# A fused vision-transformer kernel: the rows of the first two expert pair tiles come from an early reload plus one-hot products, filler products go, and the orders of work are planned anew

## What was changed

The first two pair tiles (experts 0 to 3, 64 rows each) are no longer transposed from the full reload. After the stores of the first six token tiles have landed, SyncE loads the normed half of those two tiles' rows (task `xl`), and the stores of tiles 6 to 9 wait for that load. For tiles 6 to 9 ScalarE builds one-hot rows (1 where a token's slot equals the column number, by Abs and Relu), and TensorE multiplies the tile's normed rows with them (task `hot`) into two PSUM accumulators that also take the transposed early rows by products with the identity. ScalarE copies these accumulators to `xeT` before it waits for the ten stores. The 29 unread products are gone; the first two passes' `first_half` stand back to back, and the first late tile is turned after them. VectorE writes the slots of tiles 6 to 9 as floats first and copies them to integers. All weights in `GOAL` are different, so the order of tasks on every engine changes up to the router.

```diff
 PIECES = 6
+SENT = 6
...
-GOAL = {"exp": 461.9, "z": -51.1, "xs": 148.7, "tabs": 161.6, "cs": 128.5, "bs": -12.9, "asum": 199.0, "qs": 24.3, "fB": 247.2,
-        "fW": 104.3, "wo": 164.7, "bo": 81.2, "tok": -8.8, "tokn": 79.2, "lns0": 132.8, "lnt0": 77.3, "qk0": -158.1, "v": 69.8,
-        "km": -187.1, "s": -11.9, "pt": 86.7, "pv": 10.9, "ot": 27.6, "proj": 117.5, "lns1": -170.4, "lnt1": -29.5, "ffn": 64.8,
-        "ffnr": 223.7, "lns2": 87.9, "lnt2": 53.6, "qk1": 154.3, "lns3": -5.8, "lnt3": 35.9, "log": 92.0, "cnt": 104.9, "scat": -94.1,
-        "w": 467.8}
+GOAL = {"exp": 177.8, "z": -27.7, "xs": 69.5, "tabs": -86.8, "cs": -3987.2, "bs": 138.5, "asum": 189.6, "qs": -27.4, "fB": 393.8,
+        "fW": 6.4, "wo": 476.0, "bo": -192.9, "tok": -49.9, "tokn": 304.9, "lns0": 426.1, "lnt0": 63.8, "qk0": -2285.7, "v": 67.8,
+        "km": -182.6, "s": -18.5, "pt": 82.7, "pv": 16.3, "ot": 93.9, "proj": 88.1, "lns1": -3984.5, "lnt1": 119.9, "ffn": 116.2,
+        "ffnr": 951.4, "lns2": 142.6, "lnt2": -34.0, "qk1": 145.8, "lns3": -2466.2, "lnt3": 2.8, "log": 117.0, "cnt": 51.7,
+        "scat": 553.0, "w": 519.8, "xl": 324.3, "hot": 760.8}
...
-        step("pool", "scat", 0, t, ("act", "exp", 0, t), ("dve", "cnt", 0, t), ("sp", "z", 0, PIECES - 1))
+        step("pool", "scat", 0, t, ("act", "exp", 0, t), ("dve", "cnt", 0, t), ("sp", "xl", 0, 0) if t >= SENT else ("sp", "z", 0, PIECES - 1))
+        if t >= SENT:
+            step("act", "hot", 0, t, ("dve", "cnt", 0, t))
+            step("pe", "hot", 0, t, ("act", "hot", 0, t), *([("dve", "pv", 1, PAIRS - 1), ("act", "pt", 1, PAIRS - 1)] if t == SENT else []), *([("sp", "xl", 0, 0)] if t == TILES - 1 else []))
...
+    step("sp", "xl", 0, 0, ("pool", "scat", 0, SENT - 1), ("pe", "s", 1, PAIRS - 1))
...
+        slotrow = sb("slotrow", [128, 2 * 128])
+        slotf = sb("slotf", [TROWS, TILES])
+        hot = sb("hot", [TROWS, TILES - SENT, 2 * 128])
...
+        Xp = [Op, PTp]
...
+                if kind == "xl":
+                    sp.wait_ge(s_full, 2 * PAIRS)
+                    sp.wait_ge(scattered, 16 * SENT)
+                    for p in range(2):
+                        sp.dma_start(xe[:, pair_tile(p), DIM:2 * DIM], xbuf[128 * p:128 * p + 128, DIM:2 * DIM]).then_inc(xn_here, 16)
+                    continue
...
                 if kind == "a1":
+                    sp.dma_start(slotrow[:, :], k["k_slot"][0, :].partition_broadcast(128)).then_inc(l_slot, 16)
...
-            for t in range(0, XTILES, 2):
+            sp.wait_ge(pair_turned, 2)
+            for t in (4, 0, 2, 6, 8, 10):
                 sp.dma_start(xe[:, t, :], xbuf[128 * xrow[t]:128 * xrow[t] + 128, :]).then_inc(xe_loaded[t], 16)
...
+                    if n >= SENT:
+                        pool.wait_ge(xn_here, 32)
...
+                elif kind == "hot":
+
+                    if n == SENT:
+                        pe.wait_ge(on_ready, 2 * PAIRS)
+                        pe.wait_ge(pt_ready, 2 * PAIRS)
+                    pe.wait_ge(hot_ready, n - SENT + 1)
+                    r = rows(n)
+                    if n == TILES - 1:
+                        pe.wait_ge(xn_here, 32)
+                    for p in range(2):
+                        if n == TILES - 1:
+                            for kc in range(KC):
+                                mm(Xp[p][:, kc * 128:(kc + 1) * 128], xe[:, pair_tile(p), DIM + kc * 128:DIM + kc * 128 + 128], ident, is_transpose=True,
+                                   start=False, stop=False, skip_group_check=True)
+                        for kc in range(KC):
+                            ins = mm(Xp[p][:, kc * 128:(kc + 1) * 128], xnd[0:r, n, kc * 128:kc * 128 + 128], hot[0:r, n - SENT, p * 128:(p + 1) * 128],
+                                     start=n == SENT and kc == 0, stop=n == TILES - 1, skip_group_check=True)
+                        if n == TILES - 1:
+                            ins.then_inc(pair_turned, 1)
...
-            pe.wait_ge(p_ready, 2 * PAIRS)
-            for n in range(29):
-                mm(Sp[:, n % 2, 0:128], ones[:, :], ident[:, :], start=True, stop=True)
             for use in last_uses:
                 emptied(pe, use)
-            turn(Yp[0], pair_tile(0)).then_inc(pair_turned, 1)
-            first_half(0)
-            turn(Yp[1], pair_tile(1)).then_inc(pair_turned, 1)
-            turn(Yp[0], late_tile(0)).then_inc(late_turned, 1)
             for g in range(EXP // 4):
-                if g:
-                    first_half(3 * g)
+                first_half(3 * g)
                 first_half(3 * g + 1)
+                if g == 0:
+                    turn(Yp[0], late_tile(0)).then_inc(late_turned, 1)
                 turn_hidden(3 * g)
...
+                elif kind == "hot":
+                    r = rows(n)
+                    if n == SENT:
+                        act.wait_ge(l_slot, 16)
+                    act.wait_ge(slotf_ready, n - SENT + 1)
+                    link(eng.activation(hot[0:r, n - SENT, :], slotrow[0:r, :], ACT.Abs, scale=-1.0, bias=slotf[0:r, n:n + 1]))
+                    eng.activation(hot[0:r, n - SENT, :], hot[0:r, n - SENT, :], ACT.Relu, scale=-1.0, bias=1.0).then_inc(hot_ready, 1)
...
-            act.wait_ge(scattered, 16 * TILES)
-            for t in range(1, XTILES, 2):
-                act.dma_start(xe[:, t, :], xbuf[128 * xrow[t]:128 * xrow[t] + 128, :]).then_inc(xe_loaded[t], 16)
...
+            for p in range(2):
+                act.wait_ge(pair_turned, p + 1)
+                take_pair(Xp[p], p, 1)
+            act.wait_ge(scattered, 16 * TILES)
+            for t in range(1, XTILES, 2):
+                act.dma_start(xe[:, t, :], xbuf[128 * xrow[t]:128 * xrow[t] + 128, :]).then_inc(xe_loaded[t], 16)
...
-            act.wait_ge(pair_turned, 1)
-            take_pair(Yp[0], 0, 1)
-            stage(0)
-            act.wait_ge(pair_turned, 2)
-            take_pair(Yp[1], 1, 1)
             for g in range(EXP // 4):
-                if g:
-                    stage(3 * g)
+                stage(3 * g)
...
+                    if n >= SENT:
+                        eng.scalar_tensor_tensor(out=slotf[0:r, n:n + 1], in0=late[0:r, :], scalar=drop[0:r, :], in1=pos[0:r, q, 1:2],
+                                                 op0=ALU.add, op1=ALU.add).then_inc(slotf_ready, 1)
+                        dve.wait_ge(slotf_ready, n - SENT + 1)
+                        eng.tensor_copy(sloti[0:r, n:n + 1], slotf[0:r, n:n + 1]).then_inc(slots_ready, 1)
+                    else:
...
-            stage(0)
-            take_late(Yp[0], 0)
             for g in range(EXP // 4):
-                if g:
-                    stage(3 * g)
+                stage(3 * g)
                 stage(3 * g + 1)
+                if g == 0:
+                    take_late(Yp[0], 0)
```

More of the change, by code:

```diff
@@ L109, in constants @@
     turn = (np.arange(SEQ - 1 + TROWS)[None, :] % SEQ == np.arange(SEQ)[:, None]).astype(np.float32)
-    return {"k_turn": turn, "k_tab": tab, "k_mask": mask.astype(mybir.dt.np(BF16)), "k_empty": empty.reshape(128, -1)}
+    return {"k_slot": np.arange(2 * 128, dtype=np.float32)[None, :], "k_turn": turn, "k_tab": tab, "k_mask": mask.astype(mybir.dt.np(BF16)), "k_empty": empty.reshape(128, -1)}
 def score_order(w):
@@ L211 @@
 PAIR, TILE, LAYER, EAGER = 6.86, 7.45, 114.2, 1000
-GOAL = {"exp": 461.9, "z": -51.1, "xs": 148.7, "tabs": 161.6, "cs": 128.5, "bs": -12.9, "asum": 199.0, "qs": 24.3, "fB": 247.2,
[4 rows of a table removed]
+GOAL = {"exp": 177.8, "z": -27.7, "xs": 69.5, "tabs": -86.8, "cs": -3987.2, "bs": 138.5, "asum": 189.6, "qs": -27.4, "fB": 393.8,
[4 rows of a table added]
 COST = {"pe": {"tb": 1.6, "cs": 0.5, "bs": 4.3, "qs": 0.3, "fB": 1.75, "fW": 1.75, "bo": 0.9, "tok": 2.6, "lnt": 0.23, "qk": 3.47, "v": 0.88, "s0": 0.68, "s1": 0.58,
-               "pt": 0.53, "pv": 0.56, "ot": 0.19, "proj": 0.88, "ffn": 0.88, "log": 0.78, "cnt": 0.25},
+               "pt": 0.53, "pv": 0.56, "ot": 0.19, "proj": 0.88, "ffn": 0.88, "log": 0.78, "cnt": 0.25, "hot": 0.9},
         "dve": {"cw": 2.9, "cs": 2.75, "bs": 0.45, "qs": 0.6, "qz": 1.38, "wo": 1.1, "bo": 0.36, "tok": 1.1, "tokn": 1.03, "lns": 0.58, "s": 1.55,
@@ L223 @@
         "pool": {"tabs": 6.0, "xs": 0.85, "tok": 1.13, "lns": 1.22, "km": 1.2, "lnx": 0.75, "scat": 1.9},
-        "act": {"xs": 2.14, "asum": 2.2, "lnx": 0.52, "fB": 0.5, "fW": 0.5, "lnt": 0.27, "qk0": 0.95, "qk1": 2.0, "v": 0.3, "s": 0.63, "pt": 0.46, "ot": 0.2, "ffn": 0.33, "log": 0.25, "exp": 0.65},
-        "sp": {"v": 6.78, "a1": 0.8, "z": 0.6, "w": 0.7, "b2": 3.4}}
+        "act": {"xs": 2.14, "asum": 2.2, "lnx": 0.52, "fB": 0.5, "fW": 0.5, "lnt": 0.27, "qk0": 0.95, "qk1": 2.0, "v": 0.3, "s": 0.63, "pt": 0.46, "ot": 0.2, "ffn": 0.33, "log": 0.25, "exp": 0.65, "hot": 0.85},
+        "sp": {"v": 6.78, "a1": 0.8, "z": 0.6, "w": 0.7, "b2": 3.4, "xl": 5.0}}
 MODE, SWITCH = {"s": 1, "pv": 2}, 0.09
@@ L348, in wanted @@
         return GOAL["wo"]
```

(13 more changed lines are left out.)

## The program it belongs to

```python
def _L1_ffn_ref(x, Wg, bg, W1, b1, W2, b2):          # the last stage of the network
    xf = x.reshape(-1, d)                            # layer-normed rows of 32 images x 38 tokens
    cap = -(-n_tok // n_exp)                         # 1216 tokens, 16 experts: 76
    score = jax.nn.softmax(xf @ Wg + bg, axis=-1)
    gate = jnp.max(score, axis=-1)
    idx = jnp.argmax(score, axis=-1)
    onehot = jax.nn.one_hot(idx, n_exp, dtype=jnp.int32)
    pos = jnp.sum((jnp.cumsum(onehot, axis=0) - 1) * onehot, axis=-1)
    keep = pos < cap
    safe_pos = jnp.where(keep, pos, cap - 1)
    buf = jnp.zeros((n_exp, cap, d), x.dtype).at[idx, safe_pos].add(jnp.where(keep[:, None], xf, 0.0))
    h = jax.nn.relu(jnp.einsum('ecd,edh->ech', buf, W1) + b1[:, None, :])
    y = jnp.einsum('ech,ehd->ecd', h, W2) + b2[:, None, :]
    out = y[idx, safe_pos] * gate[:, None]
    return jnp.where(keep[:, None], out, 0.0).reshape(x.shape)

h = _L0_tok_ref(...)                                 # patches to tokens
h = concat(cls_tok, h)
h = h + _L0_attn_ref(_layernorm(h), ...)             # causal, quantized weights
h = h + _L0_ffn_ref(_layernorm(h), ...)              # three products and a tanh
h = h + _L1_attn_ref(_layernorm(h), ...)
h = h + _L1_ffn_ref(_layernorm(h), ...)              # routed to one of 16 experts
```

## Baseline

| | |
|---|---|
| median of 3 runs | 342.17 us (341.18 to 342.19) |
| profiled execution, first to last instruction | 338.5 us |
| PE busy | 321.4 us, 95% of the span |
| PEld / DVE / ACT / POOL busy | 235.2 / 193.6 / 172.0 / 132.2 us |
| mean granted TensorE clock | 0.982 |

### One profiled run, no edit

How to read it: one execution, slowest core, us unless ns; L and a number is a source line. 1 busy time by engine, 2 the same in 40 slices (tenths; PEclk the granted TensorE clock), 3 DMA queues, 4 the chain that set the end, 5 groups by cost and what they waited for, 6 DMA issues and landing times.

```text
span 338.5 us, 8877 instructions
## 1 busy us (share of the span) xinstructions
PE 321.4 (95%) x3254; PEld 235.2 (69%) x3254; DVE 193.6 (57%) x525; ACT 172.0 (51%) x485; POOL 132.2 (39%) x245
## 2 busy tenths in 40 slices
PE   4988999999999999999999999889999999999993
PEld 3877768888888788887888888785464464464461
DVE  4467999546558957676675998821261351351350
ACT  0869925565457765566766574601450450450440
POOL 1166887624428643654834626530002012012012
PEclk9999999999999999999999999859999999999998
DMA  7999900000000071317001118939999998974300
GB/s 228 411 396 410 424 37 24 25 14 24 25 17 19 18 252 26 137 26 251 23 20 54 50 44 264 386 109 383 380 393 367 351 395 307 353 288 146 113 10 13
DMA packets 38234, 61.05 MB, mean 180 GB/s; under 512 B 10591, under 2 KB 29000, under 8 KB 37840
## 3 DMA queue, kind: packets, MB, share of 16 engines
q1 hardware_dynamic: 33912, 51.14, 42.9%
q10 hardware_dynamic: 2632, 7.10, 5.5%
q0 software_dynamic: 1648, 2.24, 1.9%
HBM read 54.21 MB, written 8.48 MB: 185 GB/s over the span
## 4 chain that ended last, share of the span: by engine, by line
PE 83%; DVE 5%; ACT 4%; POOL 3%; issue 2%; DMA 1%; DVEq 0%; POOLq 0%
PE bank L1106 13%; PE bank L1073 13%; PE bank L959 9%; PE bank L1012 6%; PE bank L1028 5%; PE bank L999 5%; PE bank L989 5%; PE bank L970 5%; PE bank L1084 4%; PE bank L1035 3%; PE bank L1112 3%; PE bank L944 3%; PE bank L1018 2%; PE bank L893 1%; POOL rs L826 1%
## 5 line engine op out<-in xcount | busy, mean ns | idle before, releaser
L860 POOL DMA_INDIRECT out<-mid,idx x12 | 11.7, 978 | 98.5 <-DVE mid L1488 98.5
L841 POOL TENSOR_TENSOR mid<-mid,tab 128x608 f32<-128x608 f32 x32 | 38.5, 1209 | 25.7 <-PE bank L989 14.1
L1106 PE MATMUL bank<-early,mid 128*64 128x256 f32 (+1 forms) x448 | 43.7, 381 | 0.0
L1392 DVE TENSOR_REDUCE mx<-bank 102x16 f32<-102x608 f32 x32 | 25.1, 784 | 30.0 <-PE bank L989 29.8
L1269 ACT ACTIVATE mid<-bank,cols 128x64 f32<-128x64 f32 (+1 forms) x128 | 25.9, 333 | 25.1 <-PE bank L1084 25.1
L1073 PE MATMUL bank<-early,mid 128*64 128x512 f32 (+1 forms) x192 | 36.2, 596 | 0.7 <-ACT mid L1252 0.7
L1106 PEld LDWEIGHTS bank<-early,mid 128*64 128x64 f32 (+1 forms) x448 | 25.3, 123 | 15.8 <-issue 2.9
L959 PE MATMUL bank<-xnT,attn 128*128 128x256 f32 (+1 forms) x160 | 34.9, 371 | 0.7 <-DVE attn L1347 0.7
L959 PEld LDWEIGHTS bank<-xnT,attn 128*128 128x128 f32 x160 | 29.0, 190 | 4.4 <-issue 1.3
L826 POOL TENSOR_TENSOR rs<-rs,mhalf 128x1 f32<-128x1 f32 (+2 forms) x50 | 29.8, 596 | 4.2
L825 POOL TENSOR_SCALAR rs<-mv 128x1 f32<-128x1 f32 (+2 forms) x50 | 12.2, 243 | 40.3 <-DVE mv L1307 38.6
(11 more groups left out here) (154 smaller groups left out, 631.6 us busy)
## 6 DMA issues: line engine op xcount, KB each, us to landing
early<-in_w SPq DMA_DIRECT2D x52, 512.0 KB, 7.8
expert_in<-k_empty SPq DMA_DIRECT2D x6, 514.0 KB, 26.5
early<-in_xf SPq DMA_DIRECT2D x4, 768.0 KB, 16.2
early<-in_xt ACTq DMA_DIRECT2D x4, 768.0 KB, 23.0
xnT<-in_w SPq DMA_DIRECT2D x4, 512.0 KB, 7.9
tokens<-in_w SPq DMA_DIRECT2D x4, 512.0 KB, 8.9
attn<-in_w SPq DMA_DIRECT2D x4, 512.0 KB, 8.8
mid<-expert_in SPq DMA_DIRECT2D x6, 257.0 KB, 6.5
```

The costliest lines, as they stand in the source:

```text
L841: eng.tensor_tensor(km[:, n % 2], bc(kT[:, :, n * PCOLS:(n + 1) * PCOLS], 2, 4), bc(bc(quarterm[:, :], 2, PCOLS), 1, KC), ALU.mult).then_i ...
L1106: ins = mm(Yp[m % 2][a * width:(a + 1) * width, 0:DIM], hT[:, m % 2, c, a * width:(a + 1) * width], w2s[e % W2_SLOTS][:, c, :], start=c == ...
L1392: link(eng.tensor_reduce(mxv, sv, AX.X, ALU.max))
```

## Forecast, written ahead of the run

TensorE was taken to bound the kernel up to the router, then a store-reload round trip. Gains of 5.3 and 0.7 us, less 2 us of half clock, left 4.0: 342.2 to 338.2 us, 8 in 10 between 334.5 and 341.5.

## Timing with the edit

Change in run time: +0.52%.

The changed kernel takes 342.51 us (median of 20 runs, 341.24 to 346.09) against 341.04 us (339.80 to 342.81) of the kernel before in the same runs. The ratio is 1.0052, 95% interval 1.0032 to 1.0071: slower by 0.5%. The profiled executions have spans of 339.9 and 338.5 us, a difference of 1.4 us.

A forecast was written before the change was run, and what follows sets the result against it.

The forecast's parts named there:

- The lead at the third pass: After the first two expert passes: 5.3 us from the earlier start plus 0.7 us between passes, 6.0 us gained.
- The full reload: Reload of all slots before the late tiles: would land near 232 us, hidden behind 7.3 us of first products.
- The front terms: From last slot at 222.8 us to first hidden products: start about 226.5 instead of 231.8 us, 5.3 us earlier.
- The one-hot rows: Abs and Relu on ScalarE after the last slot: about 1.0 us.
- the last tile's products and transposes: On TensorE before the first expert products: four transposes and eight product passes, together 1.8 us.
- the copies: Copy between the last tile's products and the first expert products: 0.4 us.
- the delay of the last slot: Float slot and its hand-over, with VectorE's longer chain over four tiles: about 0.5 us.
- the turn and copy: Between the first two expert passes: the second follows without them, gaining another 0.7 us.
- The clock: First expert products without the unread products: about 4 us at half clock, costing 2 us.
- only fill a wait: The 9.37 us of unread products before the first expert tile: removing them alone would give nothing.
- The new orders: Order of tasks before the router: taken as neutral within 2 us.
- The named way to a slower kernel: Half clock through both first products (7.3 us) and new orders costing 1 us: about 344 us; slower given 0.07.

## Afterwards

### Why the prediction was wrong

**Outcome.** Forecast were 338.2 us and a gain of 4.0 us; measured were 342.51 against 341.04 us, slower by 0.5%.

**The main cause.** The gain at the front came, and a load that no term of the sum held took it back. The late tiles' bias is the last load in SyncE's list before the next experts' weights. In the profiled execution of the changed kernel it landed at 252.1 us; VectorE, which does its tasks in a fixed order, waited 8.85 us for it with the first expert result queued behind, and TensorE waited 4.56 us for that result. The clock fell to half in the wait and cost 2.36 us more. So a lead of 5.50 us became a lag of 1.42 us. With that one load issued earlier, at 218.8 instead of 241.3 us, the kernel took 337.47 us, 0.9887 of the kernel before (0.9844 to 0.9930); the same move in the kernel before changed nothing (1.0016, 0.9984 to 1.0048). With the load left late, but VectorE's use of it put behind the other results, the ratio was 0.9937 (0.9907 to 0.9968): about 70% of what the earlier load gives comes back in that way too. The profiled execution of that kernel had a wait of 1.59 us for weights in its place; whether that is the whole rest is open.

The gain of 1.1% with the load issued earlier is close to the forecast 4.0 us (1.2%), but partly by luck. The lead at the third pass was 5.3 instead of 6.0 us, and the 2 us of half clock that were set against it did not come.

**The step that failed.** The prediction ended its sum at the first hidden products and took for granted that an earlier start there is an earlier end. The chain of waits before was TensorE alone from there on, which says only that nothing else came last, not by how much. The trace of before had the number: VectorE's wait of 2.13 us for the bias ended with the result ready at 252.2 us, and TensorE needed it at 254.44 us. With the load where it was, a lead beyond 2.2 us could not be kept. It even landed 1.2 us later, so TensorE went on at 253.50 us with 0.9 us of its lead left, and the half clock took that and more. The full reload, which the prediction did check, was in time.

The Trainium skill, "DMA: Bandwidth & Descriptors", section on queues, rings and completion order, has that each DMA engine consumes its descriptors in ring order. The trace agrees so far as it goes: the bias, issued behind the reload and eight halves of weights, landed 10.8 us after its issue, with the DMA engines' share at 1.0 or above all that while. Issued ahead of them it landed after 6.1 us.

**The front terms.** The prediction summed up what stands between the last slot and the first expert products, and had them 5.3 us earlier; they came 4.8 us earlier (226.99 against 231.81 us). The one-hot rows took 0.51 + 0.42 = 0.93 us on ScalarE (forecast 1.0), the last tile's products and transposes 1.5 us on TensorE (forecast 1.8), and the copies (forecast 0.4) ran beside products. Too small was the delay of the last slot: it was ready at 224.2 us instead of 222.8, 1.4 us later, where 0.5 us had been put. With the turn and copy that no longer stand between the first passes the lead was 5.5 us, of a forecast 6.0 us.

**The clock.** Forecast was that without the unread products about 4 us of the first expert products run at half clock, for 2 us. That did not happen. The clock was low earlier, 0.67 and 0.50 in the two windows from 220 us, but TensorE was busy for 1.97 and 2.00 us of them, from 220.7 us on mostly with one-hot products. The granted clock was 0.98 already from 224 to 226 us, where the kernel before still had 0.50. The half clock came later, behind the wait for the bias. The prediction also held that the unread products of the kernel before only fill a wait. Taking them out alone made that kernel 0.7% slower (1.0069, 1.0038 to 1.0100); in its trace the first 16 expert products took 5.20 instead of 3.65 us. The Trainium skill, "TensorE: Matmul & The Clock Gate", Part 1, puts it as "the default state is throttled, and activity releases the throttle"; the trace agrees, with clock 0.50 behind the wait for the bias, from 252 to 258 us, although products ran again from 253.50 us, and 0.95 in the window after that.

**The new orders.** Taken as neutral within 2 us, they were a necessary part of the gain. With the old orders under the changed kernel and the bias load issued earlier, it took 342.38 us, ratio 1.0006 (0.9982 to 1.0030), against 337.47 us with the new ones. The early reload went out at 222.3 instead of 213.2 us, and every store of the last four tiles waits for it, which ended in 2.6 us of waits for late tiles; and most one-hot products came late and at half clock, so that the first expert products started 3.3 us later. How the old orders would do with weights for the two new tasks made to fit them was not tried.

**The named way to a slower kernel** was a half clock at the first products with bad orders, 344 us. The kernel became slower, but by neither: the first products ran at full clock, and the new orders were a gain.

### What to carry to other kernels

When a change lets the bottleneck engine start earlier, list what it will consume in the next stage and read for each item when it is ready against when it is used; the smallest of those slacks, here 2.2 us, bounds the gain unless that item is made ready earlier. Waits of other engines that cost nothing in the profile before are the places to look: VectorE's 2.13 us for the bias was the mark. Issue a load that is used soon ahead of those that are used later (here the bias stood behind eight loads of weights of its own size, needed one group of passes later), and don't put a late operand's wait in front of work that the bottleneck engine needs, as an engine with a fixed order passes one wait on to all that follows.

### What was not expected of the hardware

A wait of 4.56 us on TensorE cost 6.92 us in all, as the 64 products after it ran at clock 0.50 and took 5.96 instead of 3.60 us. Products nobody reads can so be worth more than an idle engine: 29 of them, in time that was idle anyhow, were worth 0.7% of this kernel. And executions that run the same code up to the router reached the first expert products at 226.99 and 230.40 us, the slower one with a granted clock of 0.83 in two stretches where the faster one had 1.00; a single profile can't tell a gain of 1% there.
